# Whole attention: pair sums of exponentials by GpSimd, and three passes of values and ones for four key blocks

**Profiler page.** How to read it: one execution, slowest core, us unless ns; L and a number is a source line. 1 busy time by engine, 2 the same in 40 slices (tenths; PEclk the granted TensorE clock), 3 DMA queues, 4 the chain that set the end, 5 groups by cost and what they waited for, 6 DMA issues and landing times. The chain is left out here.

```text
span 3747.5 us, 48950 instructions
## 1 busy us (share of the span) xinstructions
PE 3438.7 (92%) x17343; PEld 1583.1 (42%) x17345; DVE 1144.9 (31%) x2245; ACT 955.5 (25%) x1970; POOL 472.6 (13%) x450
## 2 busy tenths in 40 slices
PE   6894899889999998999999899999899998998997
PEld 2553677734444443322222254444344443343343
DVE  4545566502020302666666433000111111111111
ACT  2322455510101011355555411111111111111111
POOL 1100111111110101000000001442101001111111
PEclk8997788899999999799999989999999999999999
DMA  4228877330101021021222410214747447648752
GB/s 142 111 94 217 176 161 171 101 147 26 48 28 45 36 48 48 13 79 53 58 73 70 174 49 0 87 52 178 262 130 236 160 157 256 224 149 308 241 170 69
DMA packets 227668, 454.29 MB, mean 121 GB/s; under 512 B 63363, under 2 KB 64051, under 8 KB 227484
## 3 DMA queue, kind: packets, MB, share of 16 engines
q1 hardware_dynamic: 211212, 426.02, 35.4%
q0 software_dynamic: 13088, 22.41, 2.9%
q10 hardware_dynamic: 3184, 3.45, 0.3%
HBM read 350.16 MB, written 111.79 MB: 123 GB/s over the span
## 5 line engine op out<-in xcount | busy, mean ns | idle before, releaser
L1377 DVE TENSOR_REDUCE d_raw<-d_psM 128x1 f32<-128x512 f32 x512 | 329.4, 684 | 203.1 <-PE d_psM L1207 203.0
L1324 ACT ACTIVATE d_p<-d_psS 128x512 f32<-128x512 f32 x512 | 277.9, 594 | 240.3 <-PE d_psS L1231 239.3
L1207 PE MATMUL d_psM<-region 32*128 32x512 f32 x1024 | 314.5, 681 | 5.3 <-DMA d_ident<-const_ident_bf 5.3
L1243 PE MATMUL d_psO<-d_p,region 128*32 128x512 f32 x1024 | 271.5, 608 | 7.9 <-ACT region L1316 4.2
L1243 PE MATMUL d_psO<-d_p,d_ones 128*32 128x512 f32 x1024 | 271.5, 609 | 0.0
L1231 PE MATMUL d_psS<-region 32*128 32x512 f32 x1024 | 271.5, 602 | 0.0
L2542 DVE TENSOR_TENSOR e_zT<-e_zT,e_psU 128x512 f32<-128x512 f32 x92 | 63.2, 687 | 659.6 <-PE e_psU L2369 429.0
L2333 POOL DMA_INDIRECT out<-region,g_token x96 | 138.4, 1441 | 999.1 <-DVE region L2549 520.0
L1772 PE MATMUL c_psM<-c_xnT,c_w 128*128 128x512 f32 x512 | 222.7, 597 | 3.7 <-ACT c_xnT L1622 3.7
L1781 PE MATMUL c_psA<-c_w,c_hT 128*128 128x512 f32 x512 | 220.4, 592 | 0.0
L2369 PE MATMUL e_psG<-wg,e_zT 128*128 128x512 f32 x480 | 219.3, 600 | 0.0
(11 more groups left out here) (260 smaller groups left out, 5209.8 us busy)
## 6 DMA issues: line engine op xcount, KB each, us to landing
wg<-L_ffn_wg SPq DMA_DIRECT2D x32, 2048.0 KB, 9.8
wud<-L_ffn_wu SPq DMA_DIRECT2D x32, 2048.0 KB, 12.9
wud<-L_ffn_wd SPq DMA_DIRECT2D x32, 2048.0 KB, 12.6
xbuf<-d_blank SPq DMA_DIRECT2D x16, 1320.0 KB, 7.0
e_zT<-xbuf SPq DMA_DIRECT2D x33, 528.0 KB, 10.9
k<-a_pieces SPq DMA_DIRECT2D x8, 1323.0 KB, 5.1
b_kA<-k SPq DMA_DIRECT2D x48, 220.5 KB
region<-x SPq DMA_DIRECT2D x8, 1024.0 KB, 9.8
```

The source lines that it names most:

```text
L1207: pe.matmul(psM[bank(p, n)][:], Q[p // 2][r, c * P:(c + 1) * P], K[p // 2][r, h * BANK:(h + 1) * BANK], start=True, stop=True, tile_positi ...
L1243: mm = pe.matmul(psO[at * HD:(at + 1) * HD, :], w, probs[a][i % 2][:], start=(kt == 0), stop=(kt == KT - 1), tile_position=(0, at * HD))
L1324: act.activation(probs[a][i % 2][:], psS[bank(p, n)][:], ACT.Exp).then_inc(exp_done, 1)
L1377: dve.tensor_reduce(raw[:, g, a, c, h:h + 1], psM[bank(p, n)][:], AX.X, ALU.max).then_inc(max_taken, 1)
```

**Starting point.**

| | us |
|---|---|
| median of 3 runs | 3748.83 (3739.19 to 3750.65) |
| profiled execution | 3749.26 |
| its span | 3747.5 |
| the attention stage, from 1538 to 2143 | 605 |
| TensorE busy in the stage | 580.37 |
| VectorE busy in the stage | 380.38 |
| ScalarE busy in the stage | 332.33 |
| GpSimd busy in the stage | 19.12 |

**Reference program.**

```python
dots = jnp.einsum('bhqd,bhkd->bhqk', q, k) * SCALE
attn = jax.nn.softmax(dots, axis=-1)
out = jnp.einsum('bhqk,bhkd->bhqd', attn, v)
```

**Patch.** Each block of exponentials now has one of four buffers a head instead of two, cut from a weight tile of a later stage. GpSimd adds the exponentials of each two key blocks. The values of two blocks are multiplied in one group of four column groups (pass a: the second block's values go to the column groups that held the sums), and the values of each of the two following blocks share a group with the ones product of a pair sum (passes b and c). The sums accumulate in the other half of the bank of the transposed maxima. The copies out of PSUM come after the third block of the next half, are three instead of two, and GpSimd adds the two halves of the values before it multiplies. The first four steps stand ahead of the loop.

```diff
+    HELD = 4
+    QUADS = F // HELD
+    PASSES = 3 * QUADS
...
-        probs = [[sb(f"p{a}{i}", [P, BANK]) for i in range(2)] for a in range(2)]
+        free, buffers = 0, []
+        for _ in range(2 * HELD + 4 + 2):
+            tile, free = cut(lent, free, (BANK,))
+            buffers.append(tile)
+        probs = [buffers[a * HELD:(a + 1) * HELD] for a in range(2)]
+        pairs = [buffers[2 * HELD + 2 * a:2 * HELD + 2 * a + 2] for a in range(2)]
+        other_half = buffers[-2:]
...
-        psT = ctx.enter_context(nc.psum_tensor("d_psT", [ROWS, TOK], BF16))
+        psTN = ctx.enter_context(nc.psum_tensor("d_psTN", [P, BANK], F32))
+        psT, psN = psTN[0:ROWS, :].bitcast(BF16), psTN[ROWS:2 * ROWS, :]
...
-                def weigh(s, p, i):
-
-                    g, kt = divmod(i, KT)
+                def values(p, i, right, first, last):
+
+                    kt = i % KT
+                    for a in range(2):
+                        at = 2 * right + a
+                        mm = pe.matmul(psO[at * HD:(at + 1) * HD, :], V[p][:, kt, a * HD:(a + 1) * HD], probs[a][i % HELD],
+                                       start=first, stop=last, tile_position=(0, at * HD))
+                    return mm
+
+                def counts(j, first, last):
+
+                    for a in range(2):
+                        mm = pe.matmul(psN[a * HD:(a + 1) * HD, :], ones[:], pairs[a][j % 2], start=first, stop=last,
+                                       tile_position=(0, (2 + a) * HD))
+                    mm.then_inc(passed, 1)
+
+                def exps(s, i):
+
                     pe.wait_ge(exp_done, s * PER_STEP + 2 * i + 2 + LONGEST)
-                    if kt == 0:
-                        pe.wait_ge(o_taken, s * GROUPS_Q + g + 1)
-                    for at in range(4):
-                        a = at % 2
-                        w = V[p][:, kt, a * HD:(a + 1) * HD] if at < 2 else ones[:]
-                        mm = pe.matmul(psO[at * HD:(at + 1) * HD, :], w, probs[a][i % 2][:], start=(kt == 0), stop=(kt == KT - 1),
-                                       tile_position=(0, at * HD))
-                    mm.then_inc(o_full if kt == KT - 1 else av_done, 1)
-
-                def step(s, p, nxt):
+
+                def pass_a(s, p, q):
+
+                    exps(s, HELD * q + 1)
+                    if q % 2 == 0:
+                        pe.wait_ge(o_taken, s * GROUPS_Q + q // 2 + 1)
+                    values(p, HELD * q, 0, q % 2 == 0, False)
+                    values(p, HELD * q + 1, 1, q % 2 == 0, q % 2 == 1).then_inc(passed, 1)
+
+                def pass_b(s, p, q):
+
+                    exps(s, HELD * q + 2)
+                    pe.wait_ge(paired, s * F + HELD * q + 2 + 4)
+                    if q % 2 == 0:
+                        pe.wait_ge(sums_taken, s * GROUPS_Q + q // 2 + 1)
+                    values(p, HELD * q + 2, 0, False, False)
+                    counts(2 * q, q % 2 == 0, False)
+
+                def pass_c(s, p, q):
+
+                    exps(s, HELD * q + 3)
+                    pe.wait_ge(paired, s * F + HELD * q + 4 + 4)
+                    values(p, HELD * q + 3, 0, False, q % 2 == 1)
+                    counts(2 * q + 1, False, q % 2 == 1)
+
+                def step(s, p, nxt, behind):
...
-                        if i:
-                            weigh(s, p, i - 1)
+                        q, r = divmod(i, HELD)
+                        of = (s, p, q - 1) if q else (s - 1, (p - 1) % SLOTS, QUADS - 1)
+                        if r == 0 and (q or behind):
+                            pass_b(*of)
+                        if r == 2 and (q or behind):
+                            pass_c(*of)
+                        if r == 3:
+                            pass_a(s, p, q)
                         if i == TURN_SECOND:
                             turn(s, 1)
                         if nxt is not None and i == TURN_FIRST:
                             turn(s + 1, 0)
-                    weigh(s, p, F - 1)
...
+                pass_b(STEPS - 1, SLOTS - 1, QUADS - 1)
+                pass_c(STEPS - 1, SLOTS - 1, QUADS - 1)
...
-                def used(s, i, a):
-
-                    j = i - 2
-                    back = j < 0
-                    g, kt = divmod(j % F, KT)
-                    if kt == KT - 1:
-                        act.wait_ge(o_full, s * GROUPS_Q + (g + 1 - (GROUPS_Q if back else 0)) + GROUPS_Q)
-                    else:
-                        per = F - GROUPS_Q
-                        done = j % F - g + 1
-                        act.wait_ge(av_done, s * per + (done - (per if back else 0)) + per)
+                def unused(s, i):
+
+                    q, r = divmod(i, HELD)
+                    if r != 1:
+                        act.wait_ge(passed, s * PASSES + 3 * (q - 1) + (1, 1, 2, 3)[r] + 3)
+                    if r % 2 == 0:
+                        act.wait_ge(paired, s * F + i - 2 + 4)
 
                 def take(s, p, g):
 
                     half = slice(g * ROWS, (g + 1) * ROWS)
-                    act.wait_ge(o_full, s * GROUPS_Q + g + 1 + GROUPS_Q)
+                    act.wait_ge(passed, s * PASSES + (g + 1) * (PASSES // GROUPS_Q) + 3)
                     if g == 0:
                         act.wait_ge(o_ready, s + 1)
                     act.copy(weighed[p % 2][half, :], psO[0:ROWS, :])
-                    act.copy(sums[p % 2][half, :], psO[ROWS:2 * ROWS, :]).then_inc(o_taken, 1)
-
-                def step(s, p, nxt):
+                    act.copy(other_half[p % 2][half, :], psO[ROWS:2 * ROWS, :]).then_inc(o_taken, 1)
+                    act.copy(sums[p % 2][half, :], psN).then_inc(sums_taken, 1)
+
+                def step(s, p, nxt, behind):
                     for i in range(F):
+                        unused(s, i)
                         for a in range(2):
                             n = 2 * i + a
                             act.wait_ge(s_full, s * PER_STEP + n + 1)
-                            used(s, i, a)
-                            act.activation(probs[a][i % 2][:], psS[bank(p, n)][:], ACT.Exp).then_inc(exp_done, 1)
-                        if i == KT:
+                            act.activation(probs[a][i % HELD], psS[bank(p, n)][:], ACT.Exp).then_inc(exp_done, 1)
+                        if i == 2 and behind:
+                            take(s - 1, (p - 1) % SLOTS, 1)
+                        if i == KT + 2:
                             take(s, p, 0)
                         if i == TURN_SECOND:
                             place(s, p, 1)
                         if nxt is not None and i == TURN_FIRST:
                             place(s + 1, nxt, 0)
-                    take(s, p, 1)
...
+                def multiply(s, p, stores):
+
                     pool.wait_ge(inv_ready, s + 2)
-                    pool.wait_ge(stored[p % 2], stores_of[p])
-                    pool.tensor_tensor(out[p % 2][:], weighed[p % 2][:], sums[p % 2][:], ALU.mult).then_inc(o_ready, 1)
-
-                stores_of = {}
-                with pool.Fori(0, BODIES - 1) as it:
+                    pool.tensor_tensor(weighed[p % 2], weighed[p % 2], other_half[p % 2], ALU.add).then_inc(joined, 1)
+                    pool.wait_ge(joined, s + 1)
+                    pool.wait_ge(stored[p % 2], stores)
+                    pool.tensor_tensor(out[p % 2][:], weighed[p % 2], sums[p % 2], ALU.mult).then_inc(o_ready, 1)
+
+                def stores_of(it, p):
+
+                    return it * (32 * SLOTS // 2) + 32 * (p // 2 + 1)
+
+                def step(s, p, nxt, behind):
+                    for j in range(F // 2):
+                        q, odd = divmod(j, 2)
+                        pool.wait_ge(exp_done, s * PER_STEP + 4 * j + 4 + LONGEST)
+                        pool.wait_ge(passed, s * PASSES + 3 * (q - 1) + 2 + odd + 3)
+                        for a in range(2):
+                            pool.tensor_tensor(pairs[a][j % 2], probs[a][2 * j % HELD], probs[a][(2 * j + 1) % HELD],
+                                               ALU.add).then_inc(paired, 1)
+                        if j == F // 2 - 3 and behind:
+                            multiply(s - 1, (p - 1) % SLOTS, before[p])
...
-                    dve.wait_ge(o_taken, (s + 1) * GROUPS_Q + 1)
+                    dve.wait_ge(sums_taken, (s + 1) * GROUPS_Q + 1)
...
-                        if 1 <= i <= PARTS:
-                            invert(s - 1, (p - 1) % SLOTS, i - 1)
+                        if 3 <= i < 3 + PARTS:
+                            invert(s - 1, (p - 1) % SLOTS, i - 3)
...
-        whole_attention(nc, t, scr, spent, steps0, routing0)
+        whole_attention(nc, t, scr, spent, steps0, routing0, weights[0][3])
```

More of the change, by code:

```diff
@@ L1081, in window_attention, with whole_attention @@
     return sems
-def whole_attention(nc, t, scr, spent, steps0, routing0):
+def whole_attention(nc, t, scr, spent, steps0, routing0, lent):
```

(47 more changed lines are left out.)

**Predicted.** TensorE was taken to bound the stage; 1.0 us a step from removed passes plus 1.0 from the border, less 0.4 for copies, was put at 1.7, 28 over 16, less 2 of tail: 26 us saved, 3723 us, range 3707 to 3740.

**Effect.** Change in run time: +0.21%.

Over 15 runs each the changed kernel took 3752.76 us (median, 3746.34 to 3769.91) and the kernel before 3747.55 us (3732.17 to 3755.77): ratio 1.0021, 95% interval 1.0012 to 1.0029. The change made the kernel 0.2% slower. It had been forecast to make it 26 us faster.

A forecast was written before the change was run, and what follows sets the result against it.

The forecast's parts named there:

- The step that failed: GpSimd in the stage: 18 operations a step need 23 of 36 us, with two blocks of slack, so stay off the path.
- VectorE's slack: VectorE in a block of 1.91 us: its two reductions, 1.29 us, leave it 0.6 us.
- The gain that was forecast: Steps of the stage: removed passes and the spread step border, less waits behind copies, save 1.7 us a step, 28 over 16.
- four blocks without a pass: Within a step: a block without its pass takes about 1.91 us, not 2.18; removals save about 0.26 us each, 1.0 a step.
- an evened-out border of two steps: End of a step: spreading two passes in a row makes both border blocks 2.18 us each, 1.0 us more gained.
- the copies: Each half of a step: three ScalarE copies delay the next first pass some 0.3 us, twice a step; 0.4 us back.
- The strongest way to the other side: GpSimd additions slowed beside VectorE and ScalarE to 2.2 us each: step 39.6 us, kernel about 3778 us; chance of slower overall 0.05.
- The tail: Behind the last pass: one more GpSimd addition and a copy cost some 2 us.

**Why the prediction was wrong.**

**The step that failed.** The prediction held that the GpSimd additions would stay off the path, as they need 23 us of a step of 36 and are wanted two blocks later. Their own time and slack were right: 1.27 us each, and the passes (the products of exponentials with values and ones) waited for them 2 us among the matmuls of the whole stage and 6 us among the weight loads. What was missed is a third engine. While an addition runs, two small VectorE operations (a cast and a subtraction of 128 x 8 elements, which split the maxima of the next step) don't end before it does: 1.06 and 1.20 us instead of 0.19 and 0.20. That puts VectorE 1.9 us behind twice a step; with three PSUM banks for the scores from which it takes the maxima, TensorE then waits for it. This is the main cause: with the cast and the subtraction replaced by three reductions, the additions kept, the kernel took 3732.0 us instead of 3752.8, and 15 of the 16 steps took 545.8 us instead of 572.8. With the two operations kept and the additions cut to 8 of 512 columns, these were 0.19 and 0.20 us again and the 15 steps took 543.9 us. The additions put alone into the old kernel, where no other engine needs them, took a steady step (one without a loop turn) from 37.05 to 38.50 us, and the same replacement brought it back to 37.05.

The Trainium skill, "SBUF — State Buffer", section "Who interferes with whom", states that VectorE shares one pair of ports with GpSimd, held for a whole instruction: by a cast or copy in a two-port mode, or by a VectorE operation with two SBUF inputs against a GpSimd operation that reads SBUF, while a tensor_reduce on trn2 "never contends". The trace agrees: cast and subtraction grew to 1.06 and 1.20 us, the reductions that replaced them stayed at 0.17 and 0.19 us beside the same additions. The runs show whose operations wait for whom; that ports are the reason, and that the cast ran in a two-port mode, no run here shows.

**VectorE's slack.** The prediction left VectorE 0.6 us in a block of 1.91 us beside two reductions of 1.29 us, and stopped there. It counted neither the split of the maxima nor the reciprocal of 0.54 us, which uses that 0.6 nearly up. With seven of eight reciprocals left out, 15 steps took 558.5 us: some 14 of the 27 us go with them, most likely because four reciprocals follow the first delayed split of a step and the lag can't be worked off among them. It is a share of the loss, not a second cause: with the split undelayed and all reciprocals kept the whole 27 us came back.

**The gain that was forecast.** 1.7 us a step, from four blocks without a pass at 1.91 us and an evened-out border of two steps, less 0.4 us for the copies. (Over 16 steps this is 27 us; the sum had 28.) Once VectorE no longer lagged, 15 steps took 25.3 us less than before, 1.69 us each, and the 13 steady ones 1.64 us each. By the starts of the exponentials in one such step, blocks without a pass took 1.93 us and the two at the border 2.17 and 2.18, forecast as 2.18 each; the rest, copies among it, cost some 0.5 us, an estimate by difference. So this part of the mechanism held. In the changed kernel as it was, VectorE's lag took the gain back.

**The strongest way to the other side** was put down as slower additions, at 2.2 us each. They stayed at 1.27 us; it was VectorE's two operations beside them that slowed. That GpSimd's work might cost the gain was seen, by what mechanism was not.

**The tail.** "Some 2 us" was short. From the end of the last exponential to the end of the last copy it took 2.36 us before and 5.49 us after, since the last pass now waits for the last additions, and one addition of 1.26 us comes behind: 4.4 us.

**What the kernel with reductions still lacked** is not all explained. It gained 14.4 us on the kernel before (3746.38 to 3731.98), where 26 had been forecast, though its 15 steps gained 25.3. The tail is 2.4 us more than forecast. In its profiled execution the granted clock also fell by half in the last step, shown here by the table of stretches (length; busy us and count of TensorE, its weight loads, VectorE, ScalarE and GpSimd; clock, DMA share, GB/s):

```profile
2086.00:2100.00 14.00, 13.05 (x82) 3.86 (x78) 2.89 (x8) 7.62 (x15) 8.02 (x7) 1.00 0.39 144
2100.00:2115.00 15.00, 14.74 (x50) 3.43 (x48) 0.00 (x0) 5.99 (x11) 8.23 (x8) 0.51 0.24 89
2115.00:2127.00 12.00, 9.55 (x40) 1.68 (x38) 0.38 (x1) 3.81 (x7) 3.71 (x3) 0.62 0.99 373
```

TensorE had been busy 13.05 of 14 us ahead of it. From the last copy of the maxima to the last exponential it took 34.3 us there, 25.8 us in the changed kernel with cast and subtraction and 26.5 us before, both at a clock of 1.00 in that stretch: some 8 us lost. With the additions of 8 columns, the clock was 0.50 in the last 4.9 us of it, and the stretch took 27.5 us. So it is not in every execution; how often it comes, and what in the change brings it on, no run shows.

**What to carry to other kernels.**

Before work goes to GpSimd, look not only at its own time and slack but at the VectorE operations beside it. Here a cast and a subtraction with two inputs in SBUF ended only with the GpSimd instruction under way, although they were 128 x 8 elements small. The price is VectorE's lag: read it where another engine waits for VectorE with the fewest buffers between, here three PSUM banks. When an engine's busy time grows and its count doesn't, compare the mean durations of its smallest groups first. And where such operations are few, try a form that doesn't wait (here small reductions); that alone turned this change from 0.2% slower to 0.4% faster.

**What the runs showed of the hardware.**

- A VectorE operation of 0.19 us can take 1.2 us in the profile without more idle time ahead of it (1.0 us for the 30 subtractions together, before and after): the wait for GpSimd is inside its duration, and no view of waits names it. All 60 such operations ended 0.04 to 0.06 us behind a GpSimd addition, and the additions kept their 1.26 to 1.28 us.
- Reciprocals of 128 x 64 with input and output in SBUF kept 0.54 us beside the additions, and small reductions from SBUF to SBUF their 0.17 and 0.19 us.
- Two steps, those in which the loop comes round, take some 8 us more than the others in the kernel before (44.9 and 45.4 us against 37.05). In each the granted clock was 0.50 for 10.2 us (from 1685.9 and from 1842.9); it fell while TensorE stood idle for 3.15 us, both times. How much of the 8 us is the clock's was not separated. With the reductions alone they took 43.9 and 44.9 us, with the unused additions and the reductions 47.2 and 48.1. Why the additions lengthen them wasn't tried.
- The stage began with TensorE at half its clock (0.50 of full speed, the 1.2 GHz level) from about 1498 to 1539 in the kernel before. The changed kernel's first exponential came 5.7 us earlier (1529.64 against 1535.34), and its clock rose only at about 1540, so that 3.8 us of the lead were left at the second copy of the maxima (1540.63 against 1544.43). The lead is no gain of the change: in the kernel before with the reductions alone the first exponential came at 1527.23. Executions differ by that much ahead of the stage.
